# Attention and filter kernel on one core: two vector-engine jobs, one root, half a product and two value products change places

**Trace summary.** How to read it: one execution, slowest core, us unless ns; L and a number is a source line. 1 busy time by engine, 2 the same in 40 slices (tenths; PEclk the granted TensorE clock), 3 DMA queues, 4 the chain that set the end, 5 groups by cost and what they waited for, 6 DMA issues and landing times.

```text
span 13963.9 us, 400145 instructions
## 1 busy us (share of the span) xinstructions
PE 13416.5 (96%) x158560; PEld 11898.8 (85%) x158560; DVE 9455.4 (68%) x23485; ACT 11113.6 (80%) x20736; POOL 9712.0 (70%) x16823
## 2 busy tenths in 40 slices
PE   7999999999999999999999999999999999999999
PEld 6888888888888888888888888888888888888888
DVE  6766666666766666666676666766667666677665
ACT  6887888878888788787888877888778887788877
POOL 5667766677666776666766667667676676766667
PEclk9999999999999999999999999999999999999999
DMA  3244222343223432234322343223432234322342
GB/s 92 78 106 111 77 77 77 103 111 82 76 76 99 111 86 77 75 97 111 91 76 76 91 111 94 75 77 88 110 97 76 76 87 108 101 76 76 84 108 60
DMA packets 1998658, 1242.80 MB, mean 89 GB/s; under 512 B 79748, under 2 KB 1931140, under 8 KB 1996804
## 3 DMA queue, kind: packets, MB, share of 16 engines
q1 hardware_dynamic: 1996804, 1217.21, 33.1%
HBM read 570.85 MB, written 268.44 MB: 60 GB/s over the span
## 4 chain that ended last, share of the span: by engine, by line
PE 71%; DVE 17%; ACT 5%; issue 5%; POOL 1%; DMA 1%; SPq 0%; DVEq 0%; POOLq 0%
PE ps L1150 70%; DVE nblk L870 4%; ACT t L664 2%; DVE t L1046 2%; DVE nrun L874 2%; DVE stc L762 2%; DVE srun L858 2%; DVE mrun L859 2%; DVE pt L864 1%; ACT yb L696 1%; DVE bexp L877 1%; ACT z L679 1%; POOL xn L524 1%; DMA p<-t 1%; ACT v L658 0%
## 5 line engine op out<-in xcount | busy, mean ns | idle before, releaser
L1150 PE MATMUL ps<-dn_t,yb 128*128 128x64 f32 (+1 forms) x32768 | 5079.1, 255 | 0.0
L1150 PEld LDWEIGHTS ps<-dn_t,yb 128*128 128x128 f32 x32768 | 4711.5, 190 | 18.5 <-issue 14.8
L494 POOL TENSOR_SCALAR yb<-yb 128x532 f32<-128x532 f32 x4096 | 2584.4, 631 | 1442.4 <-ACT yb L696 1437.9
L1046 DVE TENSOR_TENSOR t<-ps,t 128x266 f16<-128x266 f32 x4096 | 1755.8, 433 | 2675.8 <-ACT t L664 2675.8
L1150 PE MATMUL ps<-up,xn 128*128 128x266 f16 x12288 | 3274.6, 278 | 244.3 <-DVE t L1046 147.0
L664 ACT ACTIVATE t<-ps 128x266 f16<-128x266 f32 x4096 | 1589.2, 393 | 1751.5 <-PE ps L1150 1694.9
L696 ACT ACTIVATE yb<-ps,bias_b 128x532 f32<-128x532 f32 x4096 | 2860.6, 699 | 39.7 <-PE ps L1150 39.3
L1150 PEld LDWEIGHTS ps<-up,xn 128*128 128x128 f16 x12288 | 1698.5, 139 | 472.0 <-DVE t L1046 290.8
L1150 PE MATMUL ps<-up_a,t 128*128 128x138 f16 x15360 | 2025.4, 222 | 20.2 <-DMA p<-t 15.2
L1150 PE MATMUL ps<-up_b,p 128*128 128x138 f16 x15360 | 2024.1, 223 | 0.0
L486 POOL TENSOR_TENSOR xh<-xh,pt 128x512 f32<-128x512 f32 x992 | 1638.2, 1653 | 316.5 <-DVE pt L905 316.0
(11 more groups left out here) (168 smaller groups left out, 27927.9 us busy)
## 6 DMA issues: line engine op xcount, KB each, us to landing
xc<-in_x SPq DMA_DIRECT2D x512, 512.0 KB, 4.7
xh<-in_x SPq DMA_DIRECT2D x480, 512.0 KB, 5.6
p<-t SPq DMA_DIRECT2D x1920, 128.0 KB, 2.5
out<-xh SPq DMA_DIRECT2D x480, 512.0 KB, 3.2
t<-t SPq DMA_DIRECT2D x960, 128.0 KB, 2.5
xn<-in_x SPq DMA_DIRECT2D x64, 512.0 KB, 5.2
xh<-in_x SPq DMA_DIRECT2D x64, 256.0 KB, 2.9
out<-xh SPq DMA_DIRECT2D x64, 256.0 KB, 2.6
```

The lines of the kernel that those rows point to most:

```text
L494: nc.gpsimd.tensor_scalar(v, v, CLAMP, -CLAMP, ALU.min, ALU.max).then_inc(s_yc, 1)
L1046: nc.vector.tensor_tensor(t1[:, par, 1, i, :], ps[:, bank, 0:UP], t1[:, par, 0, i, :], ALU.subtract).then_inc(s_t1, 1)
L1150: return nc.tensor.matmul(o, l, r, start=start, stop=stop, skip_group_check=share)
```

**Old kernel.**

| what | before |
|---|---|
| median of three runs | 13973.6 us (13960.37 to 13974.25) |
| profiled execution: own time, span | 13966.83 us, 13963.9 us |
| granted TensorE clock | 0.999 |
| PE busy | 13416.5 us (96%) |
| ACT busy | 11113.6 us (80%) |
| POOL busy | 9712.0 us (70%) |
| DVE busy | 9455.4 us (68%) |
| DMA queue with the kernel's transfers | 33.1% of 16 engines' span |
| PE's share of the chain that ended last | 71% |

**Task.**

```python
# layer 0: heads of 64 channels, S = H*W positions
A  = Wa @ xh + ba;  Bm = Wb @ xh + bb;  V = Wv @ xh + bv
G  = einsum(A, softmax(Bm over positions))
Z  = einsum(G, softmax(V over the head's channels))
x  = x + Z
# layer 1: per channel, separable 12-tap filters
y = 4 * upfirdn(gn(x), up_filter, up=2)           # 128 -> 266 rows and columns
y = leaky_relu(y + bias, 0.2) * sqrt(2);  y = clip(y, -256, 256)
y = upfirdn(y, down_filter, down=2)               # 266 -> 128
x = x + y
```

**Change tried.** On VectorE, one of the two `c_stats` of a batch leaves the last image for another one, and the second half's `add_out` goes from image 5 to image 7. On ScalarE the square root of the odd batches goes from image 7 to image 6. On TensorE the second half's `down_columns` is cut in two, half at image 4 and half at image 6, with its remainder there; the value products of blocks 0 and 1 go from behind the last sums and from `values` to the steps of blocks 30 and 31 of the first pass. On the SyncE queue a row swap goes ahead of the store of the finished images.

```diff
--- before.py
+++ after.py
@@ -395,12 +395,12 @@
                         sp.wait_ge(s_t1, IMG * (g + 1) + HALF)
                         swap_rows(n, 1 - par, 0, 1)
                         swap_rows(n, 1 - par, 0, 2)
+                    if after(1):
+                        sp.wait_ge(s_th, IMG * (g + 2))
+                        swap_rows(n, 1 - par, 1, 0)
                     if before(1):
                         sp.wait_ge(s_o, 2 * g + OCREDIT)
                         sp.dma_start(out_row[u, :, bass.ts(j - 1, IMG), :], xh[:, bass.ts(j - 1, IMG), :]).then_inc(s_st[1 - par], 16)
-                    if after(1):
-                        sp.wait_ge(s_th, IMG * (g + 2))
-                        swap_rows(n, 1 - par, 1, 0)
 
                 def store_last(half):
                     c, stored = last_half[half]
@@ -709,7 +709,7 @@
                         first = not before(1)
                         if first and i == 2:
                             sqrt1(slice(1, 2), 1)
-                        if i == IMG - 1 and par and after(3):
+                        if i == IMG - 2 and par and after(3):
                             sqrt1(slice(1, 2), j // 2 + 2)
                         when = (4, 5, 6, 7) if first else (0, 2, 4, 6)
                         if i == when[0] and after(2) and par == 0:
@@ -1095,7 +1095,7 @@
                             down_low(g, i // 2 - 2)
                         if i == IMG - 1 and not after(1):
                             down_low(g, 2)
-                        if before(1) and i in (3, 5):
+                        if before(1) and i in (3, 7):
                             add_out(g - 1, j - 1, i // 4, o_ps)
                         if group and i in (0, 1):
                             next_stats(q, i, False)
@@ -1110,10 +1110,10 @@
                             last = group_stats(j // 2 + 2, when.index(i))
                             if i == 6:
                                 last.then_inc(s_st1, 1)
-                        if more and after(2) and i == IMG - 1:
+                        when = (3, 7) if first else (1, 7) if par else (5, 7)
+                        if more and after(2) and i in when:
                             dve.wait_ge(s_xc[par], 16 * (XCH // 2 * (u + 1) + j // 2 + 1))
-                            c_stats(2 * j)
-                            c_stats(2 * j + 1)
+                            c_stats(2 * j + when.index(i))
                         if more and after(1) and not after(2) and i % 2:
                             dve.wait_ge(s_xc[i // 4], 16 * XCH // 2 * (u + 2))
                             c_stats(2 * j + i // 2)
@@ -1228,11 +1228,15 @@
                                   True, share=True)
                     last.then_inc(s_v, 1)
 
-                steps(pe, NBLK, RING, lambda k, r, before, after: attend_block(u, k, r, before, after), head=RING)
+                def attend(k, r, before, after):
+                    if not after(2):
+                        value(k + 2 - NBLK, r + 2 - RING)
+                    attend_block(u, k, r, before, after)
+
+                steps(pe, NBLK, RING, attend, head=RING)
                 for k in range(2):
                     sum_block(NBLK * u + NBLK - 2 + k, k)
                     v_t(k, k)
-                value(0, 0)
                 subtract_max(0, 0)
 
                 pe.wait_ge(s_xbar, u + 1)
@@ -1251,8 +1255,9 @@
                 def values(k, r, before, after):
                     par = r % 2
                     if before(1):
-                        value(k, r)
-                        if not before(2):
+                        if before(2):
+                            value(k, r)
+                        else:
                             pe.wait_ge(s_g, u + 1)
                         z(k - 1, 1 - par)
                         subtract_max(k, par)
@@ -1334,8 +1339,8 @@
                             last = mm3(o, yr_2[par][:, 0, v], yr_2[par][:, 1, v], dr_2[:, 0, q, :], dr_2[:, 1, q, :], False)
                         last.then_inc(s_dz, 1)
 
-                def down_columns(half, bank):
-                    for r in range(HALF):
+                def down_columns(half, bank, images=range(HALF)):
+                    for r in images:
                         o = bank[:, r * W:(r + 1) * W]
                         a, b = ([z1[:, half, i, r, c, :] for i in range(2)] for c in range(2))
                         mm3(o[:, 0:DA], *a, dn_2[:, 0, DB - DA:DB], dn_2[:, 1, DB - DA:DB], r == 0)
@@ -1398,8 +1403,11 @@
                                 pe.wait_ge(s_z1, 4 * (g - 1) + 2 * half + 2 + DCREDIT)
                                 pe.wait_ge(s_zr, g + ONE)
                                 pe.wait_ge(s_o, 2 * (g - 1) + half + OCREDIT)
-                                down_columns(half, o_ps)
-                                down_remainder(half, o_ps)
+                                down_columns(half, o_ps, range(HALF // (half + 1)))
+                            if i == 6:
+                                down_columns(1, o_ps, range(HALF // 2, HALF))
+                            if i in (2, 6):
+                                down_remainder(i // 4, o_ps)
                         if not after(1) and more:
                             if i == 2:
                                 norm0_average(u + 1)
```

**Outcome.** The kernel now needs 1.3% less time.

| what | before | after |
|---|---|---|
| median (lowest to highest) | 13971.4 us (13960.4 to 13974.3) | 13784.4 us (13783.8 to 13787.6) |
| ratio after / before, 95% interval | | 0.9868 (0.9851 to 0.9885) |
| span of the profiled execution | 13963.9 us | 13782.2 us |
| granted TensorE clock | 0.999 | 0.999 |
| PE, weight loads (PEld), DVE busy | 13416.5, 11898.8, 9455.4 us | 13320.2, 11886.7, 9518.8 us |

A forecast was written before the change was run, and what follows sets the result against it. TensorE, busy 96% of the span, was taken as the bound, so only its waits could be won: 13973.6 - 134 + 5 = 13845 us. The forecast given was 13847 us, between 13812 and 13920.

The forecast's parts named there:

- The odd ends: Filter part, odd batch ends: earlier root and moved `c_stats` win 0.70 of 0.79 us wait for `t1_low`, times 192: 134 us.
- The split down-columns: Filter part: the split down-columns are the same matmuls; no gain or loss was given for them.
- The late `add_out`: Filter part, a unit's end: later `add_out` holds the output bank longer and may cost PE 5 us in all.
- The rival path to a slower kernel: `add_out`, scales, one `c_stats` late in image 7, every batch's remainder waits: about 14005 us; slower by over 0.2%: chance 0.05.
- The value products: Attention part: products fill 33.8 us of exponential waits, but opening waits eat it: about 0, 15 us either way.

The follow-up runs named there:

- the odd ends freed: Changed kernel with the second `c_stats` of the odd batches in image 5 instead of image 7: 13738.3 us, ratio 0.9837.

**Why the prediction was right in direction and too small.**

The time fell from 13971.4 to 13784.4 us, 187 us (1.3%); the forecast was 13847 us (its terms add up to 13845) with a lower bound of 13812 us. TensorE bounds the kernel, and the whole gain is waits of TensorE, as forecast. The main cause is two of them. One is the wait at the end of the odd batches that have a square root on ScalarE: moving the root alone gave back 119 us. The other is a wait ahead of the up-filtered rows of image 7 that the prediction did not see: 0.25 us in 448 batches, 112 us, which the split of the down-columns filled. Both stand in the filter part.

- **The odd ends: right, a little over-sized.** The prediction gave 0.70 us of the 0.79 us wait at 192 batch ends, 134 us, to the earlier root and the moved statistics. The distance between images there fell by 0.63 us, from 3.06 to 2.43, and the places are 186: the last unit has no statistics of a next unit behind its root, and there the distance was 2.09 us already before the change. That makes 117 us. With both moves undone in the changed kernel the time rose by 135 us to 13919.6 us, with 27 us of longer steps at the even ends in it; with the root alone moved in the kernel before it fell by 119 us to 13850.0 us, and the distance by the same 0.63 us. So the root is the whole gain here, and the one `c_stats` that left only paid for the `add_out` that came into the same image (the distance is the same with and without these two moves; the `c_stats` alone was not moved in any run). What stayed, 0.34 us, is `add_out`, the scales and one `c_stats` in a row on VectorE; with that `c_stats` gone too, 46 us more went.
- **The split down-columns: the step that failed.** The prediction called them "the same matmuls" and gave them no term. They are the main cause of what was missed. Before the change PE lost 0.25 us ahead of image 7's rows in each of 14 batches of 32 units, 112 us in all. The rows of all images go through one bank, which ScalarE and VectorE must have copied out before TensorE may write the next image's rows; this round trip takes 1.23 us, and image 6 had too little other work to cover it. The split brings 0.45 us of matmuls there. With the split alone undone, save for 0.08 us of remainder matmuls, the kernel took 13853.7 us, 69 us more; the wait was 0.17 us, less than 0.25 by the 0.08 us that had stayed. The other 0.08 us is read from the distances alone.
- **Why it was missed.** The prediction took all of PE's waits from one row, 186 waits of 0.79 us. A wait that lies under the modelled end of the matmul before stands in PE's busy time. The row of the weight loads in the same profile said 290.8 us in 730 waits for the same releaser; 480 of them are ahead of image 7, and the 448 outside the units' first batches are gone after the change.
- **The late `add_out`: named, and far too small.** The prediction priced it at 5 us at the units' ends; it cost some 40 us: a kernel that keeps the old order in the last batch of each unit took 13741.9 us, 42.5 us less, and PE's wait for `add_out` was 37.5 us shorter in it. There `add_out` queues behind a `down_low` that waits for ScalarE, and PE stands 1.14 us for the bank, in every unit. The last batch has no next rows, so the split wins nothing there. The rival path to a slower kernel, a wait for `add_out` in every batch, did not come: the wait for it rose only from 31 to 63 places, one more a unit.
- **The value products: forecast as nothing, worth 22 us.** The waits behind them did open, as forecast (the spread maximum, 13.1 us in 32 places), but they ate only part of the 33.8 us that was filled. In a middle unit the attention part is 0.52 us shorter; putting the products back cost 22 us (13806.2 us), 17 of them in the attention part.

The terms are 119 us (odd ends), 112 us (image 7: 0.25 us times 448), 22 us (values), less 42.5 us (unit's end) and less 19 us of longer waits for the row swaps by DMA, for which TensorE now waits 45 times instead of 25: 119 + 112 + 22 - 42.5 - 19 = 191.5 us, against 187 us measured. Whether the row swap's new place ahead of the store matters wasn't tried.

**What to carry to other kernels.**

Where TensorE works through a one-bank ring with other engines, take the distance from its last write to its next write of the bank (here 1.23 us) and compare it with the other work that stands between them in every step of the loop; a light step next to a heavy one is a wait, and moving matmuls without adding any is a gain. Look for such waits in the weight loads' row and in the distances between like instructions, since a wait that lies under a matmul's drawn end counts as busy. When a store or an accumulation is moved later in a loop, look at the last round by itself: what follows it is different there.

**What the runs showed that was not expected.**

One root moved by one image was worth 119 us, although the root takes 0.30 us on ScalarE: an idle time of 0.83 us on VectorE, an engine that is busy 68% of the span, stood in front of two statistics and so in front of TensorE, 186 times. It took both: in the last unit, which has the late root but no statistics of a next unit behind it, the distance between images was 2.09 us there, as at the even batch ends. And the waits for row swaps took back part of the gain: 15.2 us in the kernel before, 34.5 us in the changed one, 48.2 us with the odd ends freed. They do not simply follow the time, for with root and statistics late again (13919.6 us) they were 31.6 us, and with the split undone (13853.7 us) 24.8 us.
